# A DLRM kernel: the first span's table split on a turn, ScalarE copying three count banks there, and two pairs of the last group multiplied last

## The edit

In the first span each unit now does one step of the split: a part's high piece in one unit, its rest and mid in the next, its low in the one after, in place of both passes of a part inside one unit. TensorE does the split step between the counts and the multiplication, and waits there only for the parts that its quarter of a half table reads. The raw ring grows from 4 to 6 buffers (two lie in `z`), the store of a half table is issued one unit later, and ScalarE copies three of the four count banks, VectorE one. The model of landing times by which sums are placed has smaller constants. The last group has its own code: pairs 0 and 7 are gathered last, the second octet and pairs 1 to 6 are transposed, placed and multiplied first with zeros in the two pairs' slots, six of seven column sets of the top layer are accumulated, and then the two pairs go through transposes, a narrow Gram pass against their four slots, copies and the seventh column set. Slots of `vec` and the rows of `tw0z` are permuted to suit.

```diff
...
 PART = 7
-RAW_RING = 4
+RAW_RING, RAW_IN_VEC = 6, 4
 SHARES = (3, 3, 8, 8, 8, 8, 3, 3, 1, 3, 3, 3)
 SUMS_AT = (1, 0, 1, 1, 1, 1, 5, 1, 0, 1, 1, 0)
 STAGES = len(SHARES)
+LAST_PAIRS = (0, 7)
 ACT_SAMPLES, DVE_SAMPLES = (0, 1, 2, 3), ()
-US_HEAD, US_PAIR, US_SPLIT, US_STEP, US_DENSE, US_MARGIN = 6.0, 10.1, 24.0, 6.3, 22.0, 20.0
...
-    fetches = [(g, k) for g in range(groups) for k in range((tables - kept_of[span_of[g]]) // 2)]
+    last_order = [*octets[1], *(k for k in octets[0] if k not in LAST_PAIRS), *LAST_PAIRS]
+    fetches = [(g, k) for g in range(groups) for k in (range(tables // 2) if g < groups - 1 else last_order)
+               if k < (tables - kept_of[span_of[g]]) // 2]
     fetch_end = [sum(1 for f in fetches if f[0] <= g) for g in range(groups)]
     by_sp = {fetches.index(f): e for e, f in enumerate(ROWS_BY_SP)}
...
     parts = HALF // PART
+    part_at = list(range(parts))
+    for unit in range(units_before[0]):
+        k, r = divmod(unit, units_per_half)
+        begin, end = -(-parts * r // units_per_half), -(-parts * (r + 1) // units_per_half)
+        part_at.append(parts * (k + 1) + begin if end > begin and k + 1 < first_halves else None)
+    assert units_per_half > parts
+
...
+        def raw_part(b):
+            n = b % RAW_RING
+            home, n = (vec, n) if n < RAW_IN_VEC else (z, n - RAW_IN_VEC)
+            return home.rearrange("p a b -> p (a b)")[:, n * PART * dim:(n + 1) * PART * dim].rearrange("p (c d) -> p c d", d=dim)
+
+        def act_banks(v):
+            return 3 if v < units_before[0] else 2
+
         def beside(b, n):
             return work_ps[:, 4 * n:4 * n + 4, :].rearrange("p a b -> p (a b)")[:, 0:PART * dim].rearrange("p (c d) -> p c d", d=dim)
...
+        def last_z_out(turn, n, half):
+            at = 16 * (turn * 4 + n)
+            return count_ps[:, 2 + half, at:at + 16]
+
+        def last_z_from(r, q):
+            return count_ps[r * Q:(r + 1) * Q, 2:4, 4 * r + q:16 * 4 * turns:16]
+
+        def last_z_to(r, q):
+            return z[q * Q:(q + 1) * Q, last_set, :].rearrange("p (h t r) -> p h t r", h=2, r=4)[:, :, :, r]
+
+        def last_turned(lower, half):
+            of_pairs = count_ps[:, 3, 2 * P:4 * P].rearrange("p (k b) -> p b k", k=2)
+            rows = slice(0, dim) if lower else slice(dim, P)
+            return of_pairs[rows, half * dim:(half + 1) * dim, :]
         @block.sync
         def _(sp):
...
                     act.wait_ge(multiplied, i - 1)
-                act.activation(counts_to(v, 0, 2), counts_from(0, 2),
+                act.activation(counts_to(v, 0, act_banks(v)), counts_from(0, act_banks(v)),
                                ACT.Copy).then_inc(low_copied, 1)
             def make_high(b):
...
                 act.wait_ge(raw_in[b % RAW_RING], 16 * (b // RAW_RING + 1))
-                act.activation(part_of(b, 0), raw[:, b % RAW_RING, :, :], ACT.Copy).then_inc(high_made, 1)
+                act.activation(part_of(b, 0), raw_part(b), ACT.Copy).then_inc(high_made, 1)
             def make_mid(b):
                 act.wait_ge(rest_made, b + 1)
-                act.activation(part_of(b, 1), raw[:, b % RAW_RING, :, :], ACT.Copy).then_inc(mid_made, 1)
-
-            def split_parts(k, begin, end):
-                for j in range(begin, end):
-                    make_high(parts * k + j)
-                    if j > 0:
-                        make_mid(parts * k + j - 1)
-                if end == parts:
-                    make_mid(parts * (k + 1) - 1)
+                act.activation(part_of(b, 1), raw_part(b), ACT.Copy).then_inc(mid_made, 1)
+
+            def split_step(step):
+                if part_of_step(step) is not None:
+                    make_high(part_of_step(step))
+                if part_of_step(step - 1) is not None:
+                    make_mid(part_of_step(step - 1))
             def load_half(k):
                 s, u = uses[k // 2]
...
+            def last_group(g):
+                for n, at in enumerate((slice(1 + octets[1][0], 1 + tables // 2), slice(2, 1 + LAST_PAIRS[1]))):
+                    act.wait_ge(turned, 2 * g + n + 1)
+                    first = 0 if n == 0 else 1
+                    for half in range(2):
+                        last = act.activation(vec[half * dim:(half + 1) * dim, :, at],
+                                              work_ps[0:dim, first:first + at.stop - at.start, half * dim:(half + 1) * dim
+                                                      ].rearrange("p k b -> p b k"), ACT.Copy)
+                    last.then_inc(placed_low, 1)
+                for turn in range(turns):
+                    copy_z(g, turn)
+                act.wait_ge(turned, 2 * g + 3)
+                for half in range(2):
+                    last = act.activation(vec[half * dim:(half + 1) * dim, :, last_set:last_set + column_sets + 1:column_sets],
+                                          last_turned(True, half), ACT.Copy)
+                last.then_inc(placed_low, 1)
+                act.wait_ge(z_done, turns * (g + 1) + 1)
+                for r in range(0, 2):
+                    for q in range(4):
+                        last = act.activation(last_z_to(r, q), last_z_from(r, q), ACT.Copy)
+                last.then_inc(z_copied_act, 1)
+
             def relu_top1(g):
                 act.wait_ge(top1_done, g + 1)
                 act.activation(th1[:, :, :], work_ps[:, 0:4, :], ACT.Relu).then_inc(top1_relu, 1)
...
                 k, r = divmod(unit, units_per_half)
                 kept_units(unit, unit + 1)
-                if r == 0:
+                split_step(parts + unit)
+                if r == 1:
                     store_half(k)
-                if k + 1 < first_halves:
-                    split_parts(k + 1, parts * r // units_per_half, parts * (r + 1) // units_per_half)
             act.wait_ge(bot_loaded, 16 * 7)
             relu_bottom1(0)
             relu_bottom2(0)
             make_x(0)
             act.wait_ge(top_loaded, 16 * 7)
             for g in range(groups):
-                place_low(g, 0)
-                place_low(g, 1)
-                for turn in range(turns):
-                    copy_z(g, turn)
+                if g < groups - 1:
+                    place_low(g, 0)
+                    place_low(g, 1)
+                    for turn in range(turns):
+                        copy_z(g, turn)
+                else:
...
                     dve.wait_ge(multiplied, i - 1)
-                dve.tensor_copy(counts_to(v, 2, 4), counts_from(2, 4)).then_inc(high_copied, 1)
+                dve.tensor_copy(counts_to(v, act_banks(v), 4), counts_from(act_banks(v), 4)).then_inc(high_copied, 1)
             def sum_lookups(begin, end):
                 for n in range(begin, end):
...
                 dve.wait_ge(high_placed, b + 1)
-                dve.tensor_tensor(raw[:, b % RAW_RING, :, :], raw[:, b % RAW_RING, :, :], beside(b, 0),
+                dve.tensor_tensor(raw_part(b), raw_part(b), beside(b, 0),
                                   ALU.subtract).then_inc(rest_made, 1)
             def make_low(b):
                 dve.wait_ge(mid_placed, b + 1)
-                dve.tensor_tensor(part_of(b, 2), raw[:, b % RAW_RING, :, :], beside(b, 1), ALU.subtract).then_inc(low_made, 1)
-
-            def split_parts(k, begin, end):
-                for j in range(begin, end):
-                    make_rest(parts * k + j)
-                    if j > 0:
-                        make_low(parts * k + j - 1)
-                if end == parts:
-                    make_low(parts * (k + 1) - 1)
+                dve.tensor_tensor(part_of(b, 2), raw_part(b), beside(b, 1), ALU.subtract).then_inc(low_made, 1)
+
+            def split_step(step):
+                if part_of_step(step - 1) is not None:
+                    make_rest(part_of_step(step - 1))
+                if part_of_step(step - 2) is not None:
+                    make_low(part_of_step(step - 2))
             def add_pieces(m):
                 s, u = uses[m]
...
                 kept_units(rest.start, rest.stop)
+
+            def last_group(g, summed_to):
+                ends = (fetch_end[g] - 8, fetch_end[g] - 2)
+                for n, at in enumerate((slice(second + octets[1][0], columns), slice(second + 1, second + LAST_PAIRS[1]))):
+                    sum_lookups(summed_to, max(summed_to, ends[n]))
+                    summed_to = max(summed_to, ends[n])
+                    dve.wait_ge(turned, 2 * g + n + 1)
+                    first = 0 if n == 0 else 1
+                    if n == 1:
+                        dve.memset(vec[:, :, last_slots], 0.0)
+                    for half in range(2):
+                        last = dve.tensor_copy(vec[half * dim:(half + 1) * dim, :, at],
+                                               work_ps[dim:P, first:first + at.stop - at.start, half * dim:(half + 1) * dim
+                                                       ].rearrange("p k b -> p b k"))
```

(150 more changed lines are left out.)

## The program it belongs to

```python
x = dense_x
for W, b in bot:                                   # 13 -> 512 -> 256 -> 64
    x = relu(x @ W.T + b)
E = vmap(lambda tab, ix: tab[ix].sum(axis=1), in_axes=(0, 1), out_axes=1)(emb_tables, sparse_idx)
Tcat = concatenate([x[:, None, :], E], axis=1)     # 2048 x 27 x 64
Z = einsum('bim,bjm->bij', Tcat, Tcat)
li, lj = tril_indices(27, k=-1)
R = concatenate([x, Z[:, li, lj]], axis=1)         # 2048 x 415
h = R
for i, (W, b) in enumerate(top):                   # 415 -> 512 -> 256 -> 1
    h = h @ W.T + b
    h = sigmoid(h) if i == 2 else relu(h)
```

## The kernel as it stood

| | before |
|---|---|
| time, median of 3 runs | 1652.04 us (1648.8 to 1654.57) |
| the profiled execution | 1650.98 us, span 1649.2 us |
| TensorE matmul busy | 1443.6 us (88%) |
| VectorE busy | 1271.1 us (77%) |
| GpSimd busy | 1220.8 us (74%) |
| ScalarE busy | 1024.1 us (62%) |
| gathers, GpSimd L375 | 1288 of 947 ns, idle before them 393.4 us, of which "issue" 389.6 us |

### One profiled run, no edit

How to read it: one execution, slowest core, us unless ns; L and a number is a source line. 1 busy time by engine, 2 the same in 40 slices (tenths; PEclk the granted TensorE clock), 3 DMA queues, 4 the chain that set the end, 5 groups by cost and what they waited for, 6 DMA issues and landing times.

```text
span 1649.2 us, 43915 instructions
## 1 busy us (share of the span) xinstructions
PE 1443.6 (88%) x14892; PEld 1108.9 (67%) x14892; DVE 1271.1 (77%) x2308; ACT 1024.1 (62%) x2130; POOL 1220.8 (74%) x1297
## 2 busy tenths in 40 slices
PE   3777777899999989889999999999999998989976
PEld 1444444677777767767677777867777786777775
DVE  6979898688888887676878868787887878677643
ACT  3656565475576585766766747576675757576633
POOL 7777777777777777777777777777777777777771
PEclk9989999899999999999999999999999999999987
DMA  6666665544444343443434443343344435444410
GB/s 178 208 221 216 215 199 170 195 145 146 145 146 145 97 135 102 131 127 105 146 95 138 146 144 123 111 146 111 121 146 146 141 92 167 161 164 145 145 27 6
DMA packets 70905, 232.83 MB, mean 141 GB/s; under 512 B 29871, under 2 KB 40895, under 8 KB 61838
## 3 DMA queue, kind: packets, MB, share of 16 engines
q10 hardware_dynamic: 10390, 164.51, 25.8%
q0 software_dynamic: 41216, 42.29, 12.9%
q1 hardware_dynamic: 19078, 23.23, 4.9%
HBM read 201.02 MB, written 28.91 MB: 139 GB/s over the span
## 4 chain that ended last, share of the span: by engine, by line
PE 57%; ACT 14%; DVE 6%; issue 4%; ACTq 0%; DVEq 0%
PE kept_ps L737 29%; PE count_ps L719 10%; ACT counts L395 7%; PE work_ps L821 6%; ACT z L475 6%; PE work_ps L806 4%; DVE counts L567 3%; PE work_ps L851 2%; PE work_ps L829 2%; DVE vec L627 1%; PE work_ps L789 1%; PE work_ps L841 1%; DVE sums L583 1%; PE work_ps L814 1%; PE work_ps L858 1%
## 5 line engine op out<-in xcount | busy, mean ns | idle before, releaser
L375 POOL DMA_INDIRECT fetched<-in_emb,row_ids x1288 | 1219.3, 947 | 393.4 <-issue 389.6
L567 DVE CAST counts<-count_ps 128x784 bf16<-128x784 f32 x720 | 701.0, 974 | 279.2 <-PE count_ps L719 244.3
L395 ACT ACTIVATE counts<-count_ps 128x784 bf16<-128x784 f32 x720 | 592.5, 823 | 492.4 <-PE count_ps L719 476.5
L737 PE MATMUL kept_ps<-table,counts 128*128 128x192 bf16 x8820 | 870.8, 250 | 12.1 <-DVE table L593 6.0
L737 PEld LDWEIGHTS kept_ps<-table,counts 128*128 128x128 bf16 x8820 | 705.5, 99 | 146.3 <-issue 144.3
L719 PE MATMUL count_ps<-code_mask,lo_mask 32*128 32x392 bf16 x2880 | 257.9, 338 | 89.6 <-DVE counts L567 40.3
L559 DVE TENSOR_SCALAR code_mask<-ramp,kept_code 128x392 bf16<-128x392 f16 x720 | 244.8, 340 | 0.0
L719 PEld LDWEIGHTS count_ps<-code_mask,lo_mask 32*128 32x128 bf16 x2880 | 88.4, 91 | 225.0 <-issue 179.0
L475 ACT ACTIVATE z<-work_ps 32x56 f32<-32x56 f32 x896 | 230.3, 257 | 13.1
L583 DVE TENSOR_REDUCE sums<-fetched 128x128 f32<-128x512 f32 x161 | 164.5, 1032 | 0.1
L821 PE MATMUL work_ps<-z,tw0z_sb 128*128 128x128 f32 x896 | 108.4, 284 | 8.0 <-DVE z L639 5.1
(11 more groups left out here) (63 smaller groups left out, 544.1 us busy)
## 6 DMA issues: line engine op xcount, KB each, us to landing
table<-split_rows ACTq DMA_DIRECT2D x56, 2352.0 KB
rows_in_place<-in_emb SPq DMA_DIRECT2D x2048, 0.2 KB
split_rows<-table ACTq DMA_DIRECT2D x12, 2352.0 KB
fetched<-in_emb,row_ids POOLq DMA_INDIRECT x1288
vec<-in_kept_rows SPq DMA_DIRECT2D x84, 224.0 KB
tw0z_sb<-in_tw0z SPq DMA_DIRECT2D x1, 1792.0 KB
row_ids<-in_sparse_idx SPq DMA_DIRECT2D x1, 660.0 KB, 9.1
bw_sb<-in_bw ACTq DMA_DIRECT2D x1, 512.0 KB
```

Of the source, the lines that this page charges most:

```text
L375: pool.indirect_dma_start(out=fetched[:, n % FETCH_RING, t, l, :], out_offset=None, in_=emb_rows, in_offset=bass.IndirectOffsetOnAxis(ap=r ...
L395: act.activation(counts_to(v, 0, 2), counts_from(0, 2), ACT.Copy).then_inc(low_copied, 1)
L567: dve.tensor_copy(counts_to(v, 2, 4), counts_from(2, 4)).then_inc(high_copied, 1)
L737: last = pe.matmul(kept_out(at), counts[:, i % 2, c, :], table[:, k % 2, c, :], start=(at % 2 == 0 and h == 0 and c == 0), stop=(h == 1 an ...
```

## Timing with the edit

Change in run time: -0.72%.

The changed kernel took 1639.77 us (median of 4 runs, 1639.2 to 1640.58) against 1652.03 us before (4 runs, 1648.8 to 1654.57): a ratio of 0.9928, 95% interval 0.9908 to 0.9947. The profiled execution took 1639.2 us, its span 1637.4 us, 11.8 us less than before.

The account below looks back on a forecast made before the run. VectorE was taken to bound the first span, GpSimd's gathers the end. Last sum at 1618 to 1620, plus 0.8, 1.0, 3.7, 2.2, 0.7 and 6 us, gave about 1634.6, 14.6 less in the span: 1637 us, range 1630 to 1648.

Parts of the forecast that it names:

- The earlier first span buys nothing by itself: End of the kernel: gathers still finish at 1615, so the earlier first span only lets the last group be ready.
- The other side, two passes behind a late x, at about 1656 us: Last group: first span gains nothing, x stays at 1615, two-pass tail behind it, about 1656 us; chance of slower 0.07.
- First span 30 to 40 us earlier: First span: TensorE leaves it 30 to 40 us earlier, as VectorE sheds about 40 us of count copies over 96 units.
- Only some 19 us of the early x are needed: Last group: the gain is whole only if some 19 us of the earlier first span arrive there.
- The tail's sum, 1634.6 us: End of the kernel: last sum at 1618 to 1620, then the steps behind it, ending at about 1634.6 us.
- The narrow Gram pass: Tail, behind the last sum: 32 narrow matmuls for the last two pairs, 3.7 us.
- The seventh column set: Tail, top layer, behind the narrow pass's z copies: four matmuls, 0.7 us.
- The layers behind it to the end: Tail, from the seventh column set to the end: the same 6 us as before.

## Looking back

### Why the prediction was right, and where its terms were off

The time came out at 1639.77 us, 12.3 us less than before; 1637 had been forecast.

**The main cause.** GpSimd's gathers, a pair of tables at a time, set the pace of the end: the last one is issued at about 1614 us before and after. What the change shortens is what stands behind it, from 34.2 us to 22.7. Eleven of the last group's thirteen pairs are now transposed and multiplied, and six of seven column sets of its top layer accumulated, while the last two pairs are gathered and summed; TensorE was through with them 1.2 us after the last sum. Only the two pairs' own narrow pass and the seventh column set are left, and the chain that ends last now starts from the third-last pair's sum (1596.20 us). That needs the last group's x (the bottom layers' output) early, which the faster first span provides. Each part alone shows it: with the first span changed and the last group left as it was, 1648.55 us (ratio 0.9979); with the last group changed and the first span left as it was, 1662.09 us (1.0058, slower); with both, 1639.77 us (0.9928). Apart they sum to 6 us lost, together they gain 12.

**The earlier first span buys nothing by itself: nearly right.** It was said to open room only. With it alone the kernel gained 3.9 us (1652.46 to 1648.55, clear of the noise), while TensorE waited 25.07 us for the third-last sum and 17.97 us for the last. What stood behind the last gather shrank from 34.2 to 30.9 us, as the last sum no longer queued behind other work on VectorE, which had to wait for x.

**The other side, two passes behind a late x, at about 1656 us: right in kind.** That kernel took 1662.09 us. The two passes and the last layers needed 43.0 us behind x, where the estimate had 39 (33 and 6); the single pass had needed 33.4.

**First span 30 to 40 us earlier: right in size, wrong in its parts.** It ended 40.7 us earlier and x came 42.6 us earlier. But the sum was made from the count bank (96 copies shortened from 968 to 562 ns, some 39 us), on the reading that VectorE at 45 us busy in 50 was full. It was not: up to the end of the first span it stood idle 49.8 of 308.1 us, and 23.5 us of that were waits for TensorE inside the split. With VectorE copying two count banks again, as before, and the rest of the change kept, those waits were 1.4 us and the span still ended 29.9 us earlier. The prediction named these waits and gave them no price. The bank on top of that took 38 us off VectorE's work, as the sum had it, but 27 us of it turned into idle time, and 10.8 us came off the span. That the whole still came to about the forecast 30 to 40 us was partly luck.

**Only some 19 us of the early x are needed: supported.** x came 42.6 us earlier, and TensorE then waited 23.17 us for the third-last sum, which leaves 19.4 us that counted. With two count banks on each engine x came 14 us later than in the changed kernel (1586.57), and TensorE still waited 13.23 us for that sum. That kernel lost 3.6 us in another way: VectorE summed later, GpSimd waited 6.1 us for free buffers instead of 1.8, and its last gather came 4.4 us later.

**The tail's sum, 1634.6 us: 2.8 us short.** (Its own terms add up to 1634.4.) It put the start of the last pairs' transposes at 1620, when the six column sets are done, and it was 1618.3: the sets began 0.5 us earlier than said and took 7.16 us and not 7.9. The steps behind were given 14.4 us and took 19.1. Three terms were given too little; the others came out 0.6 us under:

- The narrow Gram pass, 3.7 us given, 5.43 measured. A row of 32 matmuls was read as the whole pass, but a pass shows 64 rows, two for each of its 32 float32 matmuls; before, the full pass took 3.76, 1.94 and 1.67 us. Nor does a narrow pass save much, 16 columns in place of 112: at a granted clock of 1.00 its first 32 rows took 1.73 us, 54 ns each, against 67 in the full pass (1.07 us for 16 rows), and at 0.50 its last 30 took 3.20 us, 107 ns each, against 117 (3.76 us for 32). All 64 at 0.50, the clock of the row that was read, would be some 6.8 us, an estimate; that the first half ran at 1.00 hid a part of the slip. The weights of 128 columns are loaded all the same, 5.35 us of loads for the 64 rows. The Trainium skill, "TensorE: Matmul & The Clock Gate", section "LDWEIGHTS (loading the stationary operand)", says that a load's time goes by its columns and not by its rows. The trace agrees in the kind: before, float32 loads of 128 columns took 187 ns with 14 rows and 192 with 128 rows, those of 64 columns 137 and of one column 82 (medians).
- The seventh column set, 0.7 us given, 2.05 measured: again eight rows and not four, and each at the lower clock, 256 ns.
- The layers behind it to the end, 6.0 us given, 8.1 measured (1629.27 to 1637.4). Before, they stood behind 9.25 us of matmuls in a row and ran at a granted clock of 1.00. Now the clock falls to 0.50 (the level of 1.2 GHz) in the narrow pass and stays there to the end; TensorE has 2.0 us without work behind that pass, before the seventh set. With matmuls put into TensorE's waits, it was 1.00 again at the second top layer, which went from 3.78 to 2.05 us, and the last from 1.01 to 0.60; the end came 16.55 instead of 20.13 us after the last sum.

The same page of the Trainium skill, section "What's actually happening", says that the throttled state is the default and that activity releases it. The trace agrees in part: 0.52 was granted while TensorE worked 0.92 us in 24, and 1.00 behind the added matmuls; but with and without them the clock fell to 0.50 in the narrow pass, where TensorE worked without a pause.

### What to carry to other kernels

Find the engine that never pauses and look at what stands behind its last pieces of work: moving other work ahead of them pays, while speeding up the rest pays little by itself (3.9 us here for 40 us gained early on). Such a reordering has a condition, that the work to be moved is ready before; if it is not, the extra pass is pure cost (9.6 us here), so change and condition have to be priced together. Once enough is moved, the limit passes to an earlier piece of that engine's work, here from the last pair's sum to the third-last's. A tail of short dependent steps can run at the lower TensorE clock, as here; look up the clock of the rows from which its matmuls are priced, and see how many rows one matmul makes.

### What had not been expected

- VectorE, 88% busy from 50 to 250 us, was not full: with the split spread over the units, and the same copies on it, its share there rose to 96% and its idle time in the first span fell from 49.8 to 28.0 us.
- Matmuls whose result nobody uses shortened the tail: 3.6 us less from the last sum to the end, though they add 63 matmuls. Of this, 2.5 us lie behind the start of the last two pairs' transposes.
- The times of kernels with the early x lie closer together: 1.4 to 2.3 us between the shortest and the longest run, against 8.7 before (18 runs) and 9.5 with the last group changed alone (6 runs). That fits an end that hangs on the gathers and no longer on the other engines, but it was not followed up.
- VectorE, made faster in the first span, caught up with the gathers. From 195 to 262 us it waits for them inside its own order of work (us in total, times, longest), and TensorE waits behind it:

```profile
PE count_ps L811 <- DVE counts L632: 9.5, 4, 4.3
DVE sums L648 <- DMA fetched<-in_emb,row_ids: 8.2, 3, 3.5
```

With two count banks on VectorE it does not wait for them at all from 20 to 278 us. So part of the gain there is lost again; as TensorE later waits 23.17 us for a sum, it costs nothing here. Whether fewer sums in the first span would bring it back was not tried.
